# Expert shares and scaled inputs made one expert ahead, between the two layers

### What is the reference?

```python
def _grouped_ffn(x, w1, w2, w3, counts):
    ...
    for e in range(num_experts):
        m = ((t >= starts[e]) & (t < ends[e])).astype(x.dtype)[:, None]
        xe = x * m
        h = jax.nn.silu(xe @ w1[e]) * (xe @ w3[e])
        out = out + h @ w2[e] * m
    return out
scores = jax.nn.softmax((xf @ gate_w.T).astype(jnp.float32), axis=-1)
_, sel = jax.lax.top_k(scores + expert_bias, TOP_K)
...
routed = xf[token_idx] * top_scores_sorted[:, None].astype(xf.dtype)
routed_out = _grouped_ffn(routed, w1, w2, w3, counts)
out = jnp.zeros_like(xf).at[token_idx].add(routed_out)
```

### What was edited?

The share products and scaled inputs of expert e + 1 are made between the first and the second layer of expert e, on TensorE and on VectorE; those of expert 0 are made ahead of the loop. `xe` has two buffers, taken in turn; the second lies in space that an early table used. VectorE no longer waits on `h13_psum` before it writes `xe`. Its loop has one trip less, with the last one written out behind it, in the first set of experts too.

```diff
@@ -373,7 +373,8 @@
         hm = arena[:, q0:q0 + 4096].rearrange("p (a b c) -> p a b c", a=2, b=4)
         ctok = arena[:, q0 + 5120:q0 + 5120 + NT * D].rearrange("p (n d) -> p n d", n=NT)
         wT = arena[:, q0 + 4096:q0 + 5120]
-        xe = arena[:, q0 + 5120:q0 + 6144].rearrange("p (a b) -> p a b", a=2)
+
+        xes = [arena[:, a:a + 1024].rearrange("p (a b) -> p a b", a=2) for a in (q0 + 5120, q0 + 7168)]
         sl = arena[:, q0 + 6144:q0 + 7168].rearrange("p (a b) -> p a b", a=2)
         b2e = [carve([E, D]) for i in range(2)]
         pick = carve([E, 2, P])
@@ -1633,8 +1634,8 @@
                         for c in range(3):
                             pair = 2 * ((half + c) % 2)
                             pe.wait_ge(hm_ready, ONE + 3 * s + c + 1)
-                            mm(bank[pair], W1p[:, par, c * P:c * P + P], xe[:, half, :], start=True, stop=True)
-                            mm(bank[pair + 1], W3[:, par, c * P:c * P + P], xe[:, half, :], start=True,
+                            mm(bank[pair], W1p[:, par, c * P:c * P + P], xes[par][:, half, :], start=True, stop=True)
+                            mm(bank[pair + 1], W3[:, par, c * P:c * P + P], xes[par][:, half, :], start=True,
                                stop=True).then_inc(h13_psum, 1)
                     else:
                         for c in range(4):
@@ -1697,19 +1698,24 @@
                     slots()
                     return
 
+                def shares(e, par, loaded_):
+
+
+                    pe.wait_ge(w_loaded[par], loaded_)
+                    for half in range(2):
+                        pe.wait_ge(xe_ready, ONE + 2 * e + half)
+                        mm(M[half], pick[:, par, :], wT[0:E, half * 512:half * 512 + 512], start=True,
+                           stop=True).then_inc(share_psum, 1)
+
                 def turn(u, more):
 
                     for par in range(2):
                         e = 2 * u + par
                         if m == 1:
-                            pe.wait_ge(w_loaded[par], base + per * (u + 1))
-                            for half in range(2):
-
-                                pe.wait_ge(xe_ready, ONE + 2 * e + half)
-                                mm(M[half], pick[:, par, :], wT[0:E, half * 512:half * 512 + 512], start=True,
-                                   stop=True).then_inc(share_psum, 1)
                             for half in range(2):
                                 hidden(e, half, par)
+                            if par == 0 or more:
+                                shares(e + 1, 1 - par, base + per * (u + 1 + par))
                         for half in range(2):
                             outputs(e, half, par)
                         if m != 1 and (par == 0 or more):
@@ -1717,6 +1723,8 @@
                             for half in range(2):
                                 hidden(e + 1, half, 1 - par)
 
+                if m == 1:
+                    shares(0, 0, base + per)
                 with pe.Fori(0, E // 2 - 1) as u:
                     turn(u, True)
                 turn(E // 2 - 1, False)
@@ -2060,15 +2068,15 @@
                                                          ALU.mult, ALU.add)
                     ins.then_inc(acc_done, 1)
 
-                with dve.Fori(0, E // 2) as u:
+                def take_shares(e, par):
+                    for half in range(2):
+                        dve.wait_ge(share_psum, ONE + 2 * e + half + 1)
+                        v.tensor_tensor(xes[par][:, half, :], M[half], hA[:, half * 512:half * 512 + 512], ALU.mult).then_inc(xe_ready, 1)
+
+                def turn(u, more):
                     for par in range(2):
                         e = 2 * u + par
                         if m == 1:
-                            for half in range(2):
-                                s = 2 * e + half
-                                dve.wait_ge(share_psum, ONE + s + 1)
-                                dve.wait_ge(h13_psum, ONE + 3 * s)
-                                v.tensor_tensor(xe[:, half, :], M[half], hA[:, half * 512:half * 512 + 512], ALU.mult).then_inc(xe_ready, 1)
                             for half in range(2):
                                 s = 2 * e + half
                                 dve.wait_ge(ey_psum, ONE + 16 * m + s)
@@ -2076,8 +2084,16 @@
                                     k = (half + c) % 2
                                     dve.wait_ge(sl_ready, ONE + 3 * s + c + 1)
                                     v.tensor_tensor(hm[:, half, c, :], bank[2 * k + 1], sl[:, k, :], ALU.mult).then_inc(hm_ready, 1)
+                            if par == 0 or more:
+                                take_shares(e + 1, 1 - par)
                         for half in range(2):
                             add(e, half)
+
+                if m == 1:
+                    take_shares(0, 0)
+                with dve.Fori(0, E // 2 - 1) as u:
+                    turn(u, True)
+                turn(E // 2 - 1, False)
                 dve.wait_ge(acc_done, ONE + 16 * m + 17)
                 link(v.scalar_tensor_tensor(x[:], acc, tgate[:, GATE[p]:GATE[p] + 1], x[:], ALU.mult, ALU.add))
 
```

### Where does the old version spend its time?

How to read it: one execution, slowest core, us unless ns; L and a number is a source line. 1 busy time by engine, 2 the same in 40 slices (tenths; PEclk the granted TensorE clock), 3 DMA queues, 4 the chain that set the end, 5 groups by cost and what they waited for, 6 DMA issues and landing times.

```text
span 2423.2 us, 60729 instructions
## 1 busy us (share of the span) xinstructions
PE 2035.7 (84%) x25646; PEld 1223.2 (50%) x25646; DVE 1303.5 (54%) x3229; ACT 967.8 (40%) x1580; POOL 430.2 (18%) x134
## 2 busy tenths in 40 slices
PE   4977968599799968653986999899999999999996
PEld 1335744355334434441333666666666666666665
DVE  6553146433433354513446766766766766766673
ACT  0332424211122212220333556555655656655653
POOL 0000000000000000022004433333332342342340
PEclk9898977799889966865898999999999999999998
DMA  7001100000000010021010000000000000000000
GB/s 232 1 1 35 35 0 1 19 27 27 1 1 1 1 35 1 1 79 26 14 46 1 2 29 21 3 29 11 13 28 11 13 28 11 13 28 11 12 2 11
DMA packets 45061, 52.23 MB, mean 22 GB/s; under 512 B 5248, under 2 KB 38992, under 8 KB 43776
## 3 DMA queue, kind: packets, MB, share of 16 engines
q1 hardware_dynamic: 43776, 46.32, 6.3%
q0 software_dynamic: 1024, 2.10, 0.3%
HBM read 44.67 MB, written 3.74 MB: 20 GB/s over the span
## 4 chain that ended last, share of the span: by engine, by line
PE 59%; DVE 18%; issue 10%; ACT 9%; DMA 1%; POOL 1%; SPq 1%; DVEq 0%; POOLq 0%; ACTq 0%
PE mixed L820 5%; PE double L1656 4%; PE single L1446 4%; ACT arena L1153 4%; PE double L710 4%; PE single L678 3%; PE double L1487 3%; PE mixed L846 3%; PE double L727 3%; PE single L1442 3%; PE mixed L1514 3%; PE double L1484 2%; DVE arena L962 2%; PE double L1482 2%; PE double L761 2%
## 5 line engine op out<-in xcount | busy, mean ns | idle before, releaser
L1235 POOL TENSOR_TENSOR arena<-arena 128x2048 f32<-128x2048 f32 x48 | 218.0, 4542 | 614.0 <-DVE arena L958 614.0
L1871 DVE TENSOR_REDUCE mx<-single 128x2 f32<-128x512 f32 (+1 forms) x320 | 208.1, 663 | 192.8 <-PE single L1446 190.2
L2153 ACT ACTIVATE arena<-double 128x1024 f32<-128x1024 f32 (+1 forms) x160 | 148.5, 982 | 314.3 <-PE double L1495 314.3
L678 PE MATMUL single<-arena 128*128 128x512 f32 x384 | 211.2, 633 | 3.6 <-DVE arena L958 2.7
L1248 POOL DMA_INDIRECT slots_in<-arena x16 | 15.5, 972 | 1041.5 <-DVEq L2018 1036.9
L1153 ACT ACTIVATE arena<-double 32x1024 f32<-32x1024 f32 x192 | 194.6, 1014 | 4.6 <-PE double L772 0.8
L957 DVE TENSOR_TENSOR arena<-single,arena 128x512 f32<-128x512 f32 x192 | 132.0, 688 | 102.2 <-ACT arena L1123 99.2
L1239 POOL TENSOR_TENSOR arena<-arena 128x2048 f32<-128x2048 f32 x48 | 172.8, 3622 | 76.6 <-DVEq L969 76.6
L1446 PE MATMUL single<-arena 32*128 32x256 bf16 (+1 forms) x640 | 144.3, 315 | 11.5 <-DVEq L1864 6.2
L820 PE MATMUL mixed<-arena 128*128 128x128 f32 x768 | 113.2, 312 | 39.1 <-DVE arena L995 39.1
L820 PEld LDWEIGHTS mixed<-arena 128*128 128x128 f32 x768 | 106.4, 217 | 60.9 <-issue 57.9
(11 more groups left out here) (289 smaller groups left out, 3591.3 us busy)
## 6 DMA issues: line engine op xcount, KB each, us to landing
arena<-in_w SPq DMA_DIRECT2D x32, 256.0 KB, 3.2
arena<-relb_line SPq DMA_DIRECT2D x2, 3072.0 KB, 21.2
arena<-in_l_wqkv SPq DMA_DIRECT2D x6, 1024.0 KB, 5.0
arena<-in_l_wqkv SPq DMA_DIRECT2D x6, 512.0 KB, 3.5
arena<-in_l_wo SPq DMA_DIRECT2D x6, 512.0 KB, 3.8
arena<-in_w SPq DMA_DIRECT2D x16, 176.0 KB
arena<-in_l_w SPq DMA_DIRECT2D x6, 384.0 KB, 2.9
arena<-in_cb SPq DMA_DIRECT2D x1, 2016.0 KB
```

The costliest lines, as they stand in the source:

```text
L678: mm(bank[k % 2], xsT[:, j * P:j * P + P], wqk[:, 512 * c:512 * c + 512], start=True, stop=True).then_inc(pj_psum, 1)
L1235: gp.tensor_tensor(t1[:, j, :], t1[:, j, :], t2[:, j, :], ALU.add).then_inc(pool_step, 1)
L1871: v.tensor_reduce(mx[:, qt, 2 * hp:2 * hp + 2], bank[i % 2].rearrange("p (h k) -> p h k", h=2)[:, :, seen_keys(p, qt)], AX.X, ALU.max).the ...
```

### What were the times without the change?

| what | value |
|---|---|
| time, median of 3 runs | 2412.15 us (2411.99 to 2420.2) |
| profiled execution: time, span | 2425.41 us, 2423.2 us |
| TensorE busy in the span | 2035.7 us (84%) |
| VectorE, ScalarE busy in the span | 1303.5 us (54%), 967.8 us (40%) |
| stretch of these experts, 473 to 645 us: TensorE busy | 157.22 of 172.00 us |
| the same: VectorE, ScalarE busy | 61.15 us, 33.48 us |
| the same: granted TensorE clock | 0.93 |

### What did the forecast say?

The prediction took TensorE to set the pace, an expert costing the sum of its three parts. About 3.25 us added against 3.06 us saved gave about +1.4 us over seven experts; it forecast 2413.5 us, between 2405 and 2422.

### What happened to the run time?

Change in run time: +0.36%.

The changed kernel takes 2419.38 us (median of 20 runs, 2415.21 to 2425.9) against 2410.93 us for the kernel before in runs beside it: ratio 1.0036, with a 95% interval of 1.0023 to 1.005. That is about 8.5 us slower. One of the 20 runs of the kernel before took 2679.97 us; leaving it out moves that median by only 0.8 us. The profiled execution of the kernel after took 2422.8 us with a span of 2420.6 us, less than the 2423.2 us of the profiled execution before, so the two spans do not show the difference; the stage does. Outside the stage the two profiles differ by 14.8 us the other way, more than the change itself; 13.4 us of that lies behind the stage, in code that the change does not touch.

What follows compares the result with a forecast made beforehand.

Steps and rivals of the forecast that it cites:

- within half a per cent: Whole kernel: forecast case that the time stays this close to the kernel before; chance 0.79.
- the way to a slower kernel: TensorE's clock: seven more slow spells around the share products add about 12.6 us, giving 2426 us; chance of slower 0.12.
- The wait changes its place and grows slightly: Between the layers, the second share product still waits for VectorE: about 3.25 us added, 3.06 us saved before the first layer.
- +0.2 us for each of seven experts, about +1.4 us: Moved share products on TensorE: second layer starts about 3.25 us later, 3.06 us vanish ahead of the first layer.
- a price of 12.6 us for seven spells: TensorE's slow clock: each spell covers about two pairs of products, so seven more at 2 x 0.9 us.
- needs the wait gone (7 x 0.88 = 6 us) and spells lost too, which nothing here brings: Faster case: TensorE's 0.88 us wait between share products must go in seven experts, and slow-clock spells too; chance 0.09.

### Why the size was missed: the wait moved as forecast, and the clock fell behind it

The kernel became about 8.5 us (0.36%) slower because moving the pair of share products between the two layers put TensorE's slow spells (short times at 1.2 instead of 2.4 GHz) on the second layer, where they cost more. In the profile of the changed kernel the seven second layers behind a moved pair took 7.18 to 8.28 us, at a granted clock of 0.66 to 0.76, against 5.55 us behind a pair at full clock; the granted clock of the whole stage of eight experts fell from 0.93 to 0.87.

The forecast of 2413.5 us, between 2405 and 2422 and most likely within half a per cent, holds the measured 2419.38 us. Its sum is not why: that explains about 1 us of the 8.5 us. The rest is the way to a slower kernel that the forecast named, the clock, to which it gave a chance of 0.12. That the time stayed within half a per cent is in part luck, because the spells that vanished ahead of the first layer (6.8 us in the profile before) paid for some of the new ones.

- **"The wait changes its place and grows slightly": right.** The two share products of the next expert, with TensorE's wait for VectorE between them, were to move as they are. The forecast gave about 3.25 us between the end of the first layer and the start of the second, against 3.06 us saved. Measured at full clock: 3.20 us. The second product still waits for VectorE, which gets to the first scaled input only after the last gated product. The order alone costs 3.20 − 3.06 = 0.14 us for each of seven experts, 1.0 us.
- **The sum of "+0.2 us for each of seven experts, about +1.4 us": this step failed in size.** It put the clock at nothing and kept it only as the way to a slower kernel, with a price of 12.6 us for seven spells, read off one ahead of the first layer (two pairs of products at about 1.8 us instead of 0.9). That price took the old spells as staying where they were; in fact they follow the pair, with its 8-row products and its stop, and moved with it. Each then cost 1.6 to 2.7 us of second layer, and up to 0.85 us of the second share product. The seven second layers took 54.14 us together, where at full clock behind a pair they take 38.89 us: 15.3 us. The share products lost 2.6 us. The four spells of 1.7 us that the profile of the kernel before shows at its first layers must be taken off. With the 1.0 us of the order that gives 15.3 + 2.6 − 6.8 + 1.0 = 12.1 us, and the stage of the profile after is 179.92 − 167.70 = 12.2 us longer.
- **How much the place costs.** With only the place undone, and the second buffer and the written-out loop trip kept, the kernel took 2411.78 us, like the one before (ratio 0.9994, 0.9972 to 1.0016), and the stage took 173.58 us against 179.92 us. Of these 6.3 us, 1.7 us is the longer pair (3.20 us against 2.96 us at the old place with VectorE's dropped wait), so about 4.6 us is the clock. The profiled execution of the kernel before had a shorter stage still (167.70 us, with slow spells in four experts instead of seven); how often the clock falls at the old place differs between these two profiles, and what decides it was not settled. The stage of one profile is therefore no measure of the change; 20 runs of each kernel give the 8.5 us.
- **That it is the clock is shown in two ways.** With a full-height product of 1.06 us (all 128 rows) added in the gap, and the order and the length of the moved piece as in the changed kernel (3.21 us against 3.20), the time fell to 2401.69 us and six of seven second layers took 5.56 us or less. With the second share product no longer waiting for VectorE, all seven did, and the time fell to 2392.34 us, 0.84% below the kernel before.
- **A faster kernel "needs the wait gone (7 x 0.88 = 6 us) and spells lost too, which nothing here brings": right that the change brings neither, wrong that both are needed.** With the added product the moved piece took as long as before, and the loss of six spells alone made the kernel faster than the one before the change (ratio 0.9956, 0.9936 to 0.9977). When one relaxed semaphore wait took both away, the stage lost 28.1 us: 9.0 us in the seven moved pairs, 1.1 us in the first expert's pair, 15.3 us of slow second layers and 2.6 us of slow share products. A ready buffer one expert ahead does not help as long as TensorE still waits inside the moved piece.

The Trainium skill, on its page "TensorE: Matmul & The Clock Gate", section "A second HAM failure mode: psum-queue depth-cycling", says of another kernel, in bf16, that frequent brief idle times between groups of matmuls made the clock swing between its two levels. The trace agrees as far as it goes: with a stop of 1.04 us inside each moved pair of 8-row products the stage's granted clock was 0.87, and without the stop 0.98.

### What carries over to other kernels?

When work is moved ahead to hide a wait, follow the wait itself: if the moved piece still hands over to another engine and back, it only stops TensorE at another place. Look at the granted clock right behind such a stop and price it by the work that will stand there, not by the work that stood there. Ask each semaphore wait what the buffer really needs: here the second product needed only the expert before, and one changed count was worth about 27 us.

### What did the runs show of the hardware?

- Adding a product can save time: one more full-height product of 1.06 us in each of seven gaps made the changed kernel 17.7 us faster, because TensorE's clock stayed at 2.4 GHz behind six of them (granted clock 1.00 in those six second layers).
- Neither the 8-row products alone nor a stop alone lowered the clock in these runs. Two 8-row products back to back (1.91 us) left the second layer at clock 1.00, and a stop of 1.05 us between full-height products in the first layer, where ScalarE loads its table, was followed by products at full speed, 0.86 us a pair. Two 8-row products with a stop of 1.04 us between them were followed by a lowered clock in all seven experts. At the old place, with a stop of 0.78 us, it was all seven too, and with 0.89 us four of seven. The timeline and the windows of the kernel without the wait show the first two cases:

```profile
555.97 1.12 PE L1637 MATMUL single<-arena 128*128 128x512 f32 x2 [1.05 <-DVE arena L2086]
```

```profile
543.97:545.93 1.96, 1.96 (x6) 0.71 (x5) 1.17 (x2) 0.60 (x1) 0.00 (x0) 1.00 0.00 0
545.93:551.48 5.55, 5.55 (x49) 5.55 (x50) 1.61 (x6) 0.00 (x0) 0.00 (x0) 1.00 0.00 0
```

- The effect is not all or none. With the gap filled, one second layer of seven still took 7.18 us; what set that one apart was not settled.
